# A slot's order on five engines, the second half of the linear layer behind both scores, and attention weights made in two halves, in a fused two-layer graph attention kernel

## What was changed

On PE a slot's end goes from linear 0, linear 1, scores 0, scores 1 to linear 0, scores 0, scores 1, linear 1 (in the last slot linear 0, scores 0, linear 1, scores 1). What hangs on linear 1 (bias, high part, low part) moves into the next slot on DVE, ACT and POOL, and the second half of the masking and the exponential move from the next slot into their own. The attention weights of a slot are multiplied and split half by half (two instructions of 256 columns in place of one of 512), and the context's first block of rows waits for each half by itself. DVE turns the next graph's features ahead of the weights; ACT takes the first third of them ahead of projection block 1. The widening of the first matmul of a projection block is left for block 0 alone, with 0, 2, 4 or 8 columns more in place of 2 to 16. At the end of the kernel the last context is made pass by pass, with 6 idle transposes in its middle in place of 18 ahead of it.

```diff
...
     WARM_MORE = 3
-    WARM_LAST = 18
+    WARM_LAST = 6
     TILE = 32
...
     LINE = 64
-    FURTHER = (((2, 4), (8, 12)), ((6, 10), (14, 16)), ((0, 0), (0, 0)))
+    FURTHER = ((0, 2), (4, 8))
     DDOF = (H / (H - 1.0)) ** 0.5
...
     def turned(h, s):
...
-    def further(s, c):
-        return FURTHER[c][s.layer][s.half]
     def project(s, c):
...
                 if step == 0 and side == 0 and not is_first(s):
-                    wide = S + further(s, c)
+                    wide = S + FURTHER[s.layer][s.half] if c == 0 else S
                 else:
...
-    def context_part(s, i, j):
-        for a, b in PASSES:
-            wide = HL if b == "hi" else H
-            last = nc.tensor.matmul(ctx_ps[:, i, 0:wide], pt[a][:, j, i * P:(i + 1) * P],
-                                    hl[b][:, j, 0:wide],
-                                    start=(j == 0 and a == b), stop=(j == NS - 1 and b == "lo"))
-        if j == NS - 1:
-            last.then_inc(ctx_done, 1)
     def context(s):
         context_bank_free(s)
-        pe.wait_ge(p_lo_ready, s.done(NS, NS))
         for i in range(NS):
             for j in range(NS):
-                context_part(s, i, j)
+                if i == 0:
+                    pe.wait_ge(p_lo_ready, s.done(NS, j + 1))
+                for a, b in PASSES:
+                    wide = HL if b == "hi" else H
+                    last = nc.tensor.matmul(ctx_ps[:, i, 0:wide], pt[a][:, j, i * P:(i + 1) * P],
+                                            hl[b][:, j, 0:wide],
+                                            start=(j == 0 and a == b), stop=(j == NS - 1 and b == "lo"))
+            last.then_inc(ctx_done, 1)
+    def context_pass(s, i, j, a, b):
+        wide = HL if b == "hi" else H
+        return nc.tensor.matmul(ctx_ps[:, i, 0:wide], pt[a][:, j, i * P:(i + 1) * P], hl[b][:, j, 0:wide],
+                                start=(j == 0 and a == b), stop=(j == NS - 1 and a == "lo"))
     def slot(s):
...
             transpose_lin(1, (s.phase - 1,))
-        linear(s, 1)
         scores(s, 0)
-        scores(s, 1)
+        if is_last(s):
+            linear(s, 1)
+            scores(s, 1)
+        else:
+            scores(s, 1)
+            linear(s, 1)
     def first():
...
     def last():
+        context_bank_free(LAST)
+        pe.wait_ge(p_lo_ready, LAST.done(NS, 1))
+        for i in range(NS):
+            for a, b in PASSES:
+                context_pass(LAST, i, 0, a, b)
         for _ in range(WARM_LAST):
             nc.tensor.transpose(spare[:, 0:P], ident[:, :], ident[:, :])
-        context_bank_free(LAST)
-        for j in range(NS):
-            pe.wait_ge(p_lo_ready, LAST.done(NS, j + 1))
-            for i in range(NS):
-                context_part(LAST, i, j)
+        pe.wait_ge(p_hi_ready, LAST.done(NS, NS))
+        for i in range(NS):
+            context_pass(LAST, i, 1, "hi", "hi")
+            context_pass(LAST, i, 1, "hi", "lo")
+        pe.wait_ge(p_lo_ready, LAST.done(NS, NS))
+        for i in range(NS):
+            context_pass(LAST, i, 1, "lo", "hi").then_inc(ctx_done, 1)
...
-    def take_h(s):
+    def take_h(s, rows):
         act.wait_ge(h_t_ready, s.done(1, 0))
-        act.wait_ge(score_done, s.done(NS, -NS))
-        for k in range(NH):
+        act.wait_ge(hl_done, s.done(NS, -NS))
+        for k in rows:
             if s.layer == 0:
...
     def last_slot(s):
         prev, before = s.shift(-1), s.shift(-2)
-        exponent(prev, 1)
+        rectify(before)
+        take_hl(prev, 1)
         take_g(s, 0)
-        rectify(before)
         take_g(s, 1)
...
         take_hl(s, 0)
-        take_hl(s, 1)
         sum_block(before, 1)
         exponent(s, 0)
+        take_hl(s, 1)
     def slot(s):
...
         prev, before, nxt = s.shift(-1), s.shift(-2), s.shift(1)
-        if exists(prev):
-            exponent(prev, 1)
-        take_g(s, 0)
         if outputs(before):
             rectify(before)
+        if exists(prev):
+            take_hl(prev, 1)
+        take_g(s, 0)
         if is_first(s):
             take_lin(0, range(NH))
-        take_g(s, 1)
-        if exists(nxt):
-            if s.first_quad and nxt.phase == STREAMS:
-                act.wait_ge(rows_loaded, 5 * 16)
-            take_h(nxt)
-        if s.layer == 0:
+            take_g(s, 1)
+        if s.first_quad and nxt.phase == STREAMS:
+            act.wait_ge(rows_loaded, 5 * 16)
+        take_h(nxt, range(1))
+        if not is_first(s):
+            take_g(s, 1)
+        take_h(nxt, range(1, NH))
+        if s.layer == 0 and not is_first(s):
             copy_mask(s)
...
         take_g(s, 2)
+        if is_first(s):
+            copy_mask(s)
         if s.first_quad and 1 <= s.phase <= NH:
...
         take_hl(s, 0)
-        take_hl(s, 1)
+        exponent(s, 0)
         if outputs(before):
             finish(before)
-        exponent(s, 0)
+        exponent(s, 1)
     def first():
...
     def weigh(s):
-        dve.wait_ge(exp_ready, s.done(NS, NS))
-        nc.vector.tensor_tensor(expd[:, :, :], expd[:, :, :], adj_t[:, s.stream],
-                                ALU.mult).then_inc(weighed_ready, NS)
-        dve.wait_ge(weighed_ready, s.done(NS, NS))
-        dve.wait_ge(ctx_done, s.done(NS, 0))
-        nc.vector.tensor_copy(pt["hi"][:, :, :], expd[:, :, :]).then_inc(p_hi_ready, NS)
-        dve.wait_ge(p_hi_ready, s.done(NS, NS))
-        nc.vector.tensor_tensor(pt["lo"][:, :, :], expd[:, :, :], pt["hi"][:, :, :].bitcast(F32),
-                                ALU.subtract).then_inc(p_lo_ready, NS)
+        for j in range(NS):
+            weigh_block(s, j)
+            split_p_block(s, j)
     def weigh_block(s, j):
...
-    def add_residual_late(s):
+    def add_residual_late(s, i):
+        yi = zy[:, s.stream, i, :]
         dve.wait_ge(x_res_loaded[s.stream], s.done_own(16, 16))
-        for i in range(NS):
-            yi = zy[:, s.stream, i, :]
-            dve.wait_ge(affine_ready, s.done_layer(NS, i + 1))
-            nc.vector.scalar_tensor_tensor(yi, yi, 0.0, x_res[:, s.stream, i, :], ALU.max,
-                                           ALU.add).then_inc(resid_ready, 1)
+        dve.wait_ge(affine_ready, s.done_layer(NS, i + 1))
+        nc.vector.scalar_tensor_tensor(yi, yi, 0.0, x_res[:, s.stream, i, :], ALU.max,
+                                       ALU.add).then_inc(resid_ready, 1)
     def last_slot(s):
         prev = s.shift(-1)
-        mask_scores(prev, 1)
+        add_bias(prev, 1)
         weigh(prev)
...
         add_bias(s, 0)
+        add_residual_late(prev, 0)
+        split_hl_late(s, 0)
+        mask_scores(s, 0)
+        add_residual_late(prev, 1)
+        weigh_block(s, 0)
         add_bias(s, 1)
-        add_residual_late(prev)
-        mask_scores(s, 0)
-        split_hl_late(s, 0)
-        split_hl_late(s, 1)
+        split_p_block(s, 0)
     def slot(s):
...
         if exists(prev):
-            mask_scores(prev, 1)
+            add_bias(prev, 1)
+            transpose_h(nxt)
             weigh(prev)
-        if s.layer == 0 and not is_first(s):
-            transpose_adj(s)
         split_g(s, 0)
...
             split_lin(0, range(NH))
-        if exists(nxt):
+        elif s.layer == 0:
+            transpose_adj(s)
+        split_g(s, 1)
+        if is_first(s):
             transpose_h(nxt)
+        if outputs(before):
+            measure(before)
+        if exists(prev):
+            measure_context(prev)
+        if outputs(before):
+            out_variance(before)
+        if s.first_quad and 1 <= s.phase <= 2:
+            split_w(1, s.phase - 1)
+        split_g(s, 2)
+        if exists(prev):
+            norm_scalars(prev)
+            if prev.layer == 1:
+                centre(prev)
         if is_first(s):
             transpose_adj(s)
-        split_g(s, 1)
-        if exists(prev):
-            measure_context(prev)
-            if prev.layer == 1:
-                centre(prev)
-            norm_scalars(prev)
-        if s.first_quad and 1 <= s.phase <= 2:
-            split_w(1, s.phase - 1)
-        if outputs(before):
-            measure(before)
-        split_g(s, 2)
-        if outputs(before):
-            out_variance(before)
+            dve.wait_ge(bias_loaded, 16)
         if s.first_quad and 1 <= s.phase <= NH:
             split_lin(1, (s.phase - 1,))
-        if is_first(s):
-            dve.wait_ge(bias_loaded, 16)
         if s.first_quad and s.phase == STREAMS:
             dve.wait_ge(rows_loaded, 5 * 16)
-        add_bias(s, 0)
-        if exists(nxt) and not outputs(before):
-            split_h(nxt)
-        add_bias(s, 1)
         if outputs(before):
             out_scalars(before)
-        if exists(nxt) and outputs(before):
-            split_h(nxt)
+        add_bias(s, 0)
+        split_h(nxt)
         mask_scores(s, 0)
+        mask_scores(s, 1)
     def first():
...
     def last():
         prev, before = LAST.shift(-1), LAST.shift(-2)
-        weigh_block(LAST, 0)
```

(33 more changed lines are left out.)

## The program it belongs to

```python
B, S, H, L = (32, 256, 384, 2)
temper = float(np.sqrt(H))
adj_tri = jnp.triu(adj, k=1)
diag_mask = jnp.triu(adj, k=0) - adj_tri
h = hidden_state
for l in range(L):
    m_left = jnp.einsum('bsh,oh->bso', h, W_left[l])
    m_right = jnp.einsum('bsh,oh->bso', h, W_right[l])
    u_left = jnp.einsum('bih,bjh->bij', h, m_left) / temper
    u_right = jnp.einsum('bih,bjh->bij', h, m_right) / temper
    u = u_left * adj_tri + u_left * diag_mask + u_right * jnp.swapaxes(adj_tri, 1, 2)
    delta_exp_u = jnp.exp(u) * adj
    attention = delta_exp_u / (jnp.sum(delta_exp_u, axis=2, keepdims=True) + 1e-10)
    h_lin = jnp.einsum('bsh,oh->bso', h, W_lin[l]) + b_lin[l]
    ctx = jnp.matmul(attention, h_lin)
    h = jax.nn.relu(_layer_norm(ctx, ln_a[l], ln_b[l]))   # std with ddof=1, eps 1e-3
x = _layernorm(x + h)                                     # last axis, eps 1e-5
```

## The kernel as it stood

| | |
|---|---|
| median of 3 runs | 960.74 us (960.24 to 962.73) |
| the profiled execution | 961.21 us, span 959.5 us, granted TensorE clock 0.996 |
| PE busy | 945.8 us (99% of the span), 6589 matmuls |
| DVE busy | 765.4 us (80%) |
| ACT busy | 523.8 us (55%) |
| POOL busy | 392.2 us (41%) |
| chain that ended last | PE 97%: projections 41%, linear 21%, scores 21%, context 14% |

### Its profile

One profiled execution on the slowest core, in us unless ns is written; L12 is line 12 of the kernel. 1 busy time (PEld: TensorE's weight loads), 2 busy tenths in 40 slices (PEclk: granted clock), 3 DMA queues, 4 the chain that ended last, 5 costly groups with the idle time before them and its releaser, 6 DMA issues.

```text
span 959.5 us, 18762 instructions
## 1 busy us (share of the span) xinstructions
PE 945.8 (99%) x6589; PEld 943.6 (98%) x6589; DVE 765.4 (80%) x1689; ACT 523.8 (55%) x1089; POOL 392.2 (41%) x422
## 2 busy tenths in 40 slices
PE   8999999999999999999999999999999999999995
PEld 8999999999999999999999999999999999999995
DVE  5887887778977788767897688877888778986787
ACT  4555655555546455455554565554655555554554
POOL 2223464235632355323563245622555315552252
PEclk9999999999999999999999999999999999999998
DMA  8743245233451334523444324533255332462101
GB/s 179 193 112 72 67 101 131 51 72 72 105 132 42 72 72 110 133 51 55 97 95 124 67 40 105 139 71 67 39 108 144 79 61 51 99 155 67 39 18 49
DMA packets 305453, 84.85 MB, mean 88 GB/s; under 512 B 268240, under 2 KB 305360, under 8 KB 305360
## 3 DMA queue, kind: packets, MB, share of 16 engines
q1 hardware_dynamic: 304016, 82.87, 38.3%
q10 hardware_dynamic: 1344, 0.79, 0.3%
HBM read 58.46 MB, written 25.17 MB: 87 GB/s over the span
## 4 chain that ended last, share of the span: by engine, by line
PE 97%; SPq 1%; DVE 1%; issue 0%; DMA 0%; POOL 0%; POOLq 0%; ACT 0%; DVEq 0%
PE proj L445 41%; PE proj L456 21%; PE score L467 21%; PE ctx_ps L482 14%; SPq L301 1%; DMA adj_tiles<-in_adj 0%; SPq L323 0%; SPq L346 0%; DVE stats L814 0%; POOL out_inv L1000 0%; DVE masked L777 0%; PE spare L407 0%; SPq L328 0%; DVE zy L825 0%; POOLq L85 0%
## 5 line engine op out<-in xcount | busy, mean ns | idle before, releaser
L581 ACT CAST g_hi<-proj 128x512 fp32r<-128x512 f32 x192 | 112.8, 588 | 157.4 <-PE proj L445 157.2
L1005 POOL TENSOR_TENSOR hl_lo<-hl_full,hl_hi 128x384 fp32r<-128x384 f32 x126 | 151.0, 1210 | 95.1 <-ACT hl_hi L586 95.1
L445 PE MATMUL proj<-ht_hi,wr_hi 128*128 128x256 f32 (+4 forms) x576 | 161.1, 280 | 0.0
L445 PE MATMUL proj<-ht_hi,wr_lo 128*128 128x256 f32 x576 | 160.5, 279 | 0.0
L445 PE MATMUL proj<-ht_lo,wr_hi 128*128 128x256 f32 x576 | 160.4, 279 | 0.0
L445 PE MATMUL proj<-ht_lo,wl_hi 128*128 128x256 f32 x576 | 159.8, 278 | 0.0
L445 PE MATMUL proj<-ht_hi,wl_lo 128*128 128x256 f32 x576 | 159.7, 278 | 0.0
L445 PE MATMUL proj<-ht_hi,wl_hi 128*128 128x256 f32 x576 | 159.7, 278 | 0.0
L762 DVE TENSOR_TENSOR g_lo<-proj,g_hi 128x512 fp32r<-128x512 f32 x192 | 129.1, 672 | 13.3 <-ACT g_hi L581 11.9
L456 PE MATMUL proj<-wt_hi,ht_hi 128*128 128x384 f32 x384 | 128.9, 336 | 1.3 <-DVE g_lo L762 1.3
L467 PE MATMUL score<-g_lo,ht_hi 128*128 128x384 f32 x384 | 129.3, 337 | 0.0
(11 more groups left out here) (107 smaller groups left out, 2324.8 us busy)
## 6 DMA issues: line engine op xcount, KB each, us to landing
x_res<-in_x SPq DMA_DIRECT2D x32, 384.0 KB, 3.9
z_rows<-zy SPq DMA_DIRECT2D x32, 384.0 KB, 2.4
tiles<-z_rows SPq DMA_DIRECT2D x128, 96.0 KB, 3.0
tiles<-in_x SPq DMA_DIRECT2D x124, 96.0 KB, 3.1
out<-zy SPq DMA_DIRECT2D x31, 384.0 KB, 2.9
adj_tiles<-in_adj SPq DMA_DIRECT2D x128, 64.0 KB, 2.6
adj_stage<-in_adj SPq DMA_DIRECT2D x32, 256.0 KB, 3.1
w_stage<-in_L_gnn_W_lin SPq DMA_DIRECT2D x2, 576.0 KB, 6.2
```

What stands on the lines that cost most here:

```text
L445: last = nc.tensor.matmul(proj[c][:, at:at + wide], w[a][:, s.layer, k, c, :], turned(ht[b], s)[:, k * S:k * S + wide], start=(step == 0), ...
L581: nc.scalar.copy(g["hi"][:, c, :], proj[c][:, :]).then_inc(g_hi_ready, 1)
L1005: nc.gpsimd.tensor_tensor(hl["lo"][:, i, 0:H], hl_full[:, i, :], hl["hi"][:, i, 0:H].bitcast(F32), ALU.subtract).then_inc(hl_lo_ready, 1)
```

## Timing with the edit

Run time went up by 6.7%.

The kernel after took 1025.96 us (median of 4 runs, 1025.23 to 1026.6) against 960.98 us, a ratio of 1.0673 with an interval of 1.0659 to 1.0687: 65 us slower. The granted clock is 0.996 in both profiled executions.

What follows compares the result with a forecast made beforehand. TensorE, 99% busy, was taken to bound the kernel. 960.7 less 0.4 (fewer widening columns), 1.5 (closer projection matmuls) and 0.7 (end), rounded up for small waits in the head, gave 958.6 us, 8 times in 10 between 953.5 and 964.5.

Steps and rivals of the forecast that it cites:

- The step that TensorE bounds the kernel: Whole kernel: TensorE 99% busy, 97% of the chain; a new order gains from closer matmuls, costs where a wait opens.
- The step that VectorE, "with the weights made early", is free in time for the last low part: Last projection block before the scores: copy and low part take 1.28 of 1.56 us, 0.28 left; second-layer slots not sure.
- The main rival: Last block's low part late in 32 second-layer slots, scores wait 0.39 us each: 970 us; chance of slower overall 0.22.
- The term of 1.5 us for projection matmuls issued closer together: Projection blocks: fewer accesses by other engines give back at most 4.5 us over 64 slots; a third counted, 1.5 us.
- The term of 0.7 us for the end: Kernel's end: masking sooner and high passes ahead of the low part give back 0.7 to 1.3 us; 0.7 taken.

## Looking back

### Why the prediction was wrong

The prediction was 958.6 us with a range of 953.5 to 964.5; the kernel took 1025.96 us.

**The main cause.** Before, GpSimd waited for the attention weights to be made before it added the residual. The change takes this wait out, and in 29 of the 61 slots between the first two and the last, those that have residual adds, GpSimd's two adds and its split of the linear layer's second half (1.02 us each undisturbed, all with two inputs in SBUF) now run while VectorE makes the weights. A multiplication, cast or subtraction of the weights that starts meanwhile is held up until GpSimd's instruction has ended: undisturbed they take 0.42, 0.29 and 0.43 us for 256 columns, held 1.14, 1.00 and 1.12. The weights' time went from 116 to 231 us, of which only about 30 us is the price of six instructions in place of three (128 times 1.137 us makes 146 us). The context on TensorE waits for them, and those slots take 16.55 us in place of 14.64: 55 us of the 64 us between the two traces.

With GpSimd's split put first and the adds held until the weights are made, and nothing else of the new order undone, the kernel took 984.98 us, 41 us less than 1025.96. With the split put first and no wait, it took 1025.33 us, so it is the overlap and not the order of GpSimd's work. With the wait taken out of the old kernel, and ScalarE's rectification moved forward for it, it took 990.91 us, 30 us more than 961.23 on the same chip, of which at most 6 us is ScalarE's part.

The Trainium skill, page "SBUF — State Buffer", section "Who interferes with whom", says that GpSimd and VectorE share one pair of SBUF ports, that it is an exclusive lock and no shared bandwidth, that a VectorE instruction with two SBUF inputs meets a GpSimd instruction that reads SBUF, and a cast only in its two-port mode. The traces agree with that rule: subtraction and multiplication (two SBUF inputs) and the fp32 cast were held up, while the low parts of the projections (one input in PSUM; 0.67 us overlapped, 0.69 not) and the turning of the features (one input; 0.97 and 0.96) were not, though the latter has its operands in SBUF, too. That the cast runs in a two-port mode fits its time: 256 columns more cost 0.43 - 0.29 = 0.14 us, where 256 columns more of the multiplication cost 0.69 - 0.42 = 0.27 us. The same page of the Trainium skill adds that the instruction that starts first decides who waits, and both sides of that are seen here: the 21 weight multiplications that started just before a GpSimd instruction took 0.38 us and were not held, and in the old kernel GpSimd's split of the linear layer took 1.74 us in place of 1.02 in 29 slots in which VectorE's split of the next features had started first.

**The step that TensorE bounds the kernel, so that only a wait that newly opens costs time.** Right, and the wait that opened did cost. But the prediction looked for one only between the last projection block's low part and the scores, and gave the context's wait for the attention weights no term. There was little to spare at that place: in the old kernel's slots with residual adds the context starts 0.15 to 0.55 us behind the weights' end, and 0.15 us is what it takes where TensorE waits for them, so 0 to 0.4 us were free, and 1.9 us a slot was lost.

**The step that VectorE, "with the weights made early", is free in time for the last low part.** This is the step that failed, in its premise: the weights were not made early. Counted from a slot's first projection matmul they were complete after 3.6 to 4.1 us before and after 6.2 to 6.4 us in the new kernel's slots with residual adds. The prediction put both the longer work of the halves and the removed wait in GpSimd's slot at nothing. The wait stands in the diff. The row that could have warned is the residual add's in the old profile, where 73.2 of its 104.7 us of idle time are a wait for the weights' low part: an engine that is 41% busy and waits for a result that it doesn't use may be kept out of the way by that wait.

**The main rival, that the scores wait for the last block's low part and the kernel takes 970 us.** The wait was named at the wrong place. In the new kernel the scores waited for it once, 1.5 us. The two halves of the scores take 3.22 us in place of 3.12, part of the 0.23 us that each of the other 32 slots lost, 7.3 us in all. How fragile the place is was underrated too: with TensorE's first scores moved ahead of the second linear half in the old kernel and nothing else rearranged, it took 1020.56 us, where I had expected 973 to 983. A lateness of 0.67 us at one place was read as a fixed cost. But once TensorE waits for VectorE in such slots, all of VectorE's work between the context and the low part is on the path.

**The term of 1.5 us for projection matmuls issued closer together.** Nothing came of it, and no run shows that accesses of other engines lengthen a run of matmuls. Two projection blocks take 4.10 to 4.25 us in slots without a stall after, and 4.11 to 4.25 before; the third block went from 2.06 to 2.12.

**The term of 0.7 us for the end.** The last slot and the end took 0.8 us more instead. The last context waits 1.6 us for GpSimd's low part of the linear layer's second half, which the new order makes late.

**What stays.** With the adds held, 24 us are still missing, two thirds of them in the same 29 slots. Moving VectorE's turning of the next features behind the weights gave 6.5 us back, so part is VectorE's queue. Two more meetings of the same kind are left, and what each costs by itself was not separated. In nearly every slot one weight instruction meets the split of the linear layer on GpSimd (1.1 to 1.2 us in place of 0.4). And in 29 slots VectorE's split of the next graph's features meets GpSimd's addition of a row to the output and takes 1.6 to 1.7 us in place of 0.95; before, it was held in no slot. The 0.1 us of the scores was not separated either; it is read from the trace only.

### What to carry to other kernels

A semaphore wait for something that the engine doesn't use may be a schedule and not a leftover. Before such a wait on GpSimd is removed, list VectorE's instructions in that stretch that read two operands from SBUF, and its casts, and add up to one full GpSimd instruction to each that may start behind one; compare that with the slack in front of the bottleneck engine, which here was 0.4 us at most. Small pieces can make it worse, since each piece can be held up anew: with the weights made whole the kernel took 8 us less. And where a consumer is moved ahead on the bottleneck engine, its producer's whole queue, not just the producer, has to fit into the shorter time.

### What the runs showed of the hardware

The hold is by whole instructions, and the one that starts second waits. (In the new kernel 122 of the 123 weight instructions that started behind a GpSimd instruction were held.) In a slow slot three GpSimd instructions and three VectorE instructions went by turns, and 1.14 us of VectorE's work for one half of the weights became 2.5 us. Over the whole kernel, 3 x 128 weight instructions were longer by 86 us in sum (231 less 146).

GpSimd is held as well, and its total hides it. Its busy time is 392.2 us before and 394.0 after, but the groups behind it moved both ways: its split of the linear layer fell from 151.0 to 133.5 us, since VectorE's split of the next features no longer starts ahead of it, while the row addition rose from 67.6 to 83.3 us and the residual adds from 59.9 to 66.1. So look at the mean time of each group, against the 1.02 us of an undisturbed one, and not at the engine's busy share.
